# Attention: maxima dealt to the steps by TensorE's columns and VectorE's load, and the maxima rows split out of PSUM

## The chip, the cores and the metric

The kernel runs on one core of one Trainium2 chip. The metric is device time in microseconds (us), the median of several runs. Engines are named TensorE (PE in the rows, PEld its weight loads), VectorE (DVE), ScalarE (ACT), GpSimd (POOL) and SyncE (SP). Lines (L618) are lines of the kernel before.

## The reference

A transformer layer with the norm behind each part, in float32, on x of 2 x 2048 x 1024:

```
qkv = x @ w_qkv.T + b_qkv          # 32 query heads, 8 key/value heads, 32 wide
q, k = rope(q), rope(k)            # each key/value head serves 4 query heads
scores = q k^T / sqrt(32), causal  # 2048 x 2048 per head
out = softmax(scores) v
x = layernorm(x + out @ w_o.T + b_o)
x = layernorm(x + ffn(x))          # 16 groups of 64: gelu(t @ up) @ down on permuted columns
```

The softmax is the exact one: each query's largest score is taken off before the exponential.

## The kernel before

Four stages follow each other: `project` (queries, keys, values and rope), `attend`, `mix` (output projection and first norm) and `feed` (the rest). The change lies in `attend`, from about 585 to 2840 us.

`attend` works on 16 *pairs* p, each one batch and one key/value head with its four query heads (`GRP`). Queries are cut in four chunks c of 512 (`CH`), keys in tiles kt of 128. A *step* is one (c, kt) with kt up to the diagonal: 40 steps a pair (`NSTEP`), numbered 0 to 39 in the order of `STEPS`: (0,0) to (0,3), (1,0) to (1,7), (2,0) to (2,11), (3,0) to (3,15). So step 16 is (2,4), step 19 is (2,7), step 32 is (3,8).

In a step TensorE makes, for the four heads, the scores with keys on the partitions (`scores`, line 683, into one of three banks of `ps_s`), the values of two steps before (`values`, line 694), and in even steps the row sums of a pair of steps (`pair_sums`, line 705). ScalarE takes the exponential out of PSUM (line 532), GpSimd masks the diagonal blocks (line 575) and adds two steps' probabilities (line 591, SBUF operands on both sides) for the row sums.

Because keys lie on the partitions, the queries' maxima must be there before a chunk's scores: two extra rows of `q_st` hold minus the maximum in two parts (a rounded one and the rest), against rows of ones in `k_st`, so that the score matmul itself subtracts it. The maxima are found one pair ahead, in *units*: a unit (j, t, g) is a matmul of 128 queries by up to 512 keys (line 673, into one of three banks of `ps_m`), which VectorE reduces: line 618 for a whole group of keys, line 614 (adds a causal table out of SBUF and takes the maximum) for the one on the diagonal, 128, 256, 384 or 512 columns wide. After the last unit of chunk c VectorE *finishes* it (`finish`): line 626 reduces the parts to `neg_max` (128 x 16), line 628 rounds it into `max_halves[:, 0]`, line 630 subtracts that from `neg_max` into `max_halves[:, 1]`. Five units later comes the unit ("rows", c), the *turn*: TensorE transposes `max_halves` into a bank of `ps_m` (line 663), VectorE copies it to `max_rows` (line 638), and SyncE stores both halves into `q_st` (line 462). The turn of chunk 3 is the last of the 164 units and comes right after the last diagonal one:

```
        if c:
            mine.insert(ROWS_AFTER, ("rows", c - 1))
        units += mine
    return units + [("rows", CPB - 1)]
```

The order is written out by hand. Each engine runs its list in order. The units of pair p + 1 are dealt to steps 20 to 39 of pair p and steps 0 to 19 of pair p + 1 (`LEAD` = 20); those of pair 0 up to `EARLY` run before the first step. `units_before(place)` says how many units lie ahead of a place in that turn of 40 steps (place 0 is step 20, place 39 is step 19). Inside a step the units are interleaved with the four scores:

```
                for j in range(GRP if x < TOTAL else 0):
                    scores(x, j)
                    upto = -(-len(ns) * (j + 1) // GRP)
                    for n in ns[done:upto]:
                        unit(p, n)
                    done = upto
```

and the values and row sums of the step stand behind them. A unit waits until VectorE has released its bank (`m_used`), a score matmul until ScalarE has read the bank three scores before (`exp_done`). The turn waits for its three VectorE operations (`max_step`).

Of the kernel before, what the change touches and what calls it, by code (L numbers as in the profile page):

```python
# [26 lines left out]
F32 = mybir.dt.float32  # L27
F32R = mybir.dt.float32r
# [3 lines left out]
AX = mybir.AxisListType  # L32

P = 128
# [4 lines left out]
CH = 512  # L39
NCH = T // CH  # L40
CPB = S // CH
# [7 lines left out]
DMA = 16  # L49
# [251 lines left out]
GRP = H // KV  # L301

STEPS = [(c, kt) for c in range(CPB) for kt in range((c + 1) * CH // P)]
NSTEP = len(STEPS)
# [4 lines left out]
SB, MB = 3, 3  # L309
TPC = CH // P  # L310
ROWS_AFTER = 5
LEAD = 20
LAG = 2
# [16 lines left out]
NUNIT = len(UNITS)  # L330


def units_before(place):

    width = [CH - max(kt * P - c * CH, 0) for c, kt in STEPS]
    width = width[LEAD:] + width[:LEAD]
    return NUNIT if place == NSTEP else (NUNIT - 1) * sum(width[:place]) // sum(width[:-1])


EARLY = units_before(NSTEP - LEAD)
# [28 lines left out]
def attend(nc, qk_halves, v_keys, identity, w_o, perm, wo_hi, wo_lo, att_o, att_l, att_inv):  # L371
    with ExitStack() as ctx:
        def sb(name, shape, dt):
            return ctx.enter_context(nc.sbuf_tensor(name, shape, dt))

        def sem(name):
            return ctx.enter_context(nc.semaphore(name))
# [12 lines left out]
        scratch = sb("scratch", [P, MB, CH], F32)  # L390
        part_max = sb("part_max", [P, GRP, QT, CPB], F32)
        neg_max = sb("neg_max", [P, GRP, TPC], F32)
        max_halves = sb("max_halves", [P, 2, GRP, TPC], F32R)
        max_rows = sb("max_rows", [2 * GRP * TPC, P], F32R)
        sums = sb("sums", [P, CH], F32)
        wo_rows = sb("wo_rows", [P, KT], I32)
        wo_in = probs[:, 0:4, :, :].rearrange("p r h c -> p (r h c)").rearrange("p (k d) -> p k d", k=KT)
# [19 lines left out]
        l_stored = [sem(f"l_stored{i}") for i in range(2)]  # L417
        m_ready = sem("m_ready")
        m_used = sem("m_used")
        max_step = sem("max_step")  # L420
        rows_loaded = sem("rows_loaded")
        dve_passed = sem("dve_passed")
        block = ctx.enter_context(nc.Block())
# [18 lines left out]
        @block.sync  # L442
        def _(sp):
            def load_q(p, c):
                b, g = divmod(p, KV)
                heads = qk_halves[b, g * GRP:(g + 1) * GRP, :, :, c * CH:(c + 1) * CH]
                sp.dma_start(q_st[0:HD, c, :, :].bitcast(F32), heads[:, 0:2].rearrange("h v i t -> (v i) h t")).then_inc(q_loaded[c], DMA)
                sp.dma_start(q_st[HD:ROWS, c, :, :].bitcast(F32), heads.rearrange("h v i t -> (v i) h t")).then_inc(q_loaded[c], DMA)

            def load_kv(p):  # L450
                b, g = divmod(p, KV)
                head = qk_halves[b, g + H].rearrange("v i t -> (v i) t")
                sp.dma_start(k_st[0:2 * HD, p % 2, :].bitcast(F32), head).then_inc(kv_loaded[p % 2], DMA)
                sp.dma_start(k_st[2 * HD:ROWS, p % 2, :].bitcast(F32), head[0:HD, :]).then_inc(kv_loaded[p % 2], DMA)
                sp.dma_start(v_st[:, p % 2, :, :], v_keys[b, g]).then_inc(kv_loaded[p % 2], DMA)

            def load_rows(p, c):

                sp.wait_ge(m_used, p * NUNIT + UNITS.index(("rows", c)) + 1 + MB)
                for half in range(2):  # L460
                    first = half * GRP * TPC
                    sp.dma_start(q_st[ROWS + half:ROWS + half + 1, c, :, :].rearrange("a h (t q) -> a (h t) q", q=P).bitcast(F32),
                                 max_rows[first:first + GRP * TPC, :].bitcast(F32)).then_inc(rows_loaded, DMA)

            def store_o(x):
                p, c, _, _ = place(x)
                b, g = divmod(p, KV)
                n = p * CPB + c
                sp.wait_ge(o_copied, n + 1)
                sp.dma_start(att_o[b, g * GRP:(g + 1) * GRP, :, c * CH:(c + 1) * CH].rearrange("h d t -> (h d) t"),  # L470
                             o_sb[:, n % 2, :]).then_inc(o_stored[n % 2], DMA)

            def store_l(x):
                p, c, _, _ = place(x)
                b, g = divmod(p, KV)
                n = p * CPB + c
                sp.wait_ge(l_copied, n + 1)
                sp.dma_start(att_l[b, g * GRP:(g + 1) * GRP, c * CH:(c + 1) * CH], l_sb[0:P:HD, n % 2, :]).then_inc(l_stored[n % 2], DMA)

            sp.dma_start(wo_rows[:, :], perm).then_inc(wo_index_in, DMA)  # L480
            load_kv(0)
            load_q(0, 0)
            sp.dma_start(ident[:, :], identity).then_inc(ident_in, DMA)
            for c in range(1, CPB):
                load_q(0, c)
            for c in range(CPB):
                if step_of_rows(0, c) < 0:
                    load_rows(0, c)
            for x in range(TOTAL + SUM_LAG + 1):
                p, step = divmod(x, NSTEP)  # L490
                if x < TOTAL and step == 2 and p + 1 < NQ:
                    if p:
                        sp.wait_ge(pv_done, p * NSTEP)
                    load_kv(p + 1)
                if ends_chunk(x - 1) and (x - 1) // NSTEP + 1 < NQ:
                    sp.wait_ge(s_ready, GRP * x)
                    load_q((x - 1) // NSTEP + 1, place(x - 1)[1])
                for q in (p, p + 1):
                    for c in range(CPB):
                        if q < NQ and x and step_of_rows(q, c) == x - 1:  # L500
                            load_rows(q, c)
                if ends_chunk(x - LAG - 1):
                    store_o(x - LAG - 1)
                if ends_chunk(x - SUM_LAG - 1):
                    store_l(x - SUM_LAG - 1)
                if x == TOTAL // 2 + 10:
                    for i in range(2):
                        sp.wait_ge(l_stored[i], DMA * (NQ // B * CPB // 2))
                    sp.dma_start(sums[:, :], att_l[0].rearrange("h (q t) -> (h q) t", t=CH)).then_inc(sums_in, DMA)
                if x == TOTAL // 2 + 24:  # L510
                    sp.wait_ge(inverted, 1)
                    sp.dma_start(att_inv[0].rearrange("h (q t) -> (h q) t", t=CH), sums[:, :]).then_inc(inverses_out, DMA)
            for i in range(2):
                sp.wait_ge(o_stored[i], DMA * (NQ * CPB // 2))
                sp.wait_ge(l_stored[i], DMA * (NQ * CPB // 2))
            sp.wait_ge(inverses_out, DMA)
# [85 lines left out]
        def _(dve):  # L602
# [18 lines left out]

            def finish(p, c, n):

                done = (p * CPB + c) * 3
                dve.wait_ge(m_used, p * NUNIT + n + 1 + MB)
                dve.tensor_reduce(neg_max[:, :, :], part_max[:, :, c * TPC:(c + 1) * TPC, :], AX.X, ALU.max, negate=True).then_inc(max_step, 1)
                dve.wait_ge(max_step, done + 1)
                dve.tensor_copy(max_halves[:, 0, :, :], neg_max[:, :, :]).then_inc(max_step, 1)
                dve.wait_ge(max_step, done + 2)
                dve.tensor_tensor(max_halves[:, 1, :, :], neg_max[:, :, :], max_halves[:, 0, :, :].bitcast(F32),  # L630
                                  ALU.subtract).then_inc(max_step, 1)

            def rows(p, n):
                before = p * CPB + UNITS[n][1]
                if before:
                    dve.wait_ge(rows_loaded, ROW_LOADS * DMA * before)
                dve.wait_ge(m_ready, p * NUNIT + n + 1)
                dve.tensor_copy(max_rows[:, :], ps_m[0:2 * GRP * TPC, (p * NUNIT + n) % MB, 0:P]).then_inc(m_used, 1)

            def maxima(p, ns):  # L640
                for n in ns:
# [15 lines left out]
        def _(pe):  # L657
            def unit(p, n):
                bank = (p * NUNIT + n) % MB
                pe.wait_ge(m_used, p * NUNIT + n + 1)  # L660
                if UNITS[n][0] == "rows":
                    pe.wait_ge(max_step, (p * CPB + UNITS[n][1]) * 3 + 3)
                    pe.transpose(ps_m[0:2 * GRP * TPC, bank, 0:P], max_halves[:, :, :, :].rearrange("p a j t -> p (a j t)").bitcast(F32),
                                 ident[:, :]).then_inc(m_ready, 1)
                else:
                    j, t, g = UNITS[n]
                    c = t // TPC
                    if (j, t % TPC, g) == (0, 0, 0):
                        pe.wait_ge(q_loaded[c], (p + 1) * Q_LOADS * DMA)
                        if c == 0:  # L670
                            pe.wait_ge(kv_loaded[p % 2], (p // 2 + 1) * KV_LOADS * DMA)
                    w = min(CH, (t + 1) * P - g * CH)
                    pe.matmul(ps_m[:, bank, 0:w], q_st[0:ROWS, c, j, t % TPC * P:(t % TPC + 1) * P],  # L673
                              k_st[0:ROWS, p % 2, g * CH:g * CH + w], start=True, stop=True).then_inc(m_ready, 1)
# [761 lines left out]
```

## Time and profile before

| | |
|---|---|
| median of 3 runs | 3742.68 us (3742.08 to 3752.97) |
| the profiled execution | 3732.47 us, of which the span is 3730.7 |
| busy: TensorE, VectorE, GpSimd, ScalarE | 3423, 2172, 2160, 1682 us |
| attention stage | about 585 to 2840 us of the span |
| mean granted clock of TensorE | 0.958 |

How to read the rows below. [...] A stretch that is one step goes from the first score matmul of it to the first of the next. [...] A *groups* row gives line, engine, operation, tiles and shape, count, then busy us and mean ns of one, then idle us of the engine before them and what ended it. In a *timeline* row "x8" merges eight instructions, and "[1.76 <-DVE part_max L618]" is idle time before it and what ended it.

### The profile page before, as it was taken

What the parts mean: (1) busy time and instruction counts of PE and PEld (TensorE: products, weight loads), DVE (VectorE), ACT (ScalarE), POOL (GpSimd) and SP (SyncE); (2) the same over time, 40 slices, a digit from 0 to 9 for tenths busy, and PEclk for the clock granted to TensorE, in tenths of its full rate; (3) what the DMA queues carried; (4) which work ended last, traced back from release to release, by engine and by line L of the source; (5) the groups of instructions that cost most, each with busy time, mean ns of one, the idle gap of its engine ahead of it and who ended that gap; (6) DMA issues with size and microseconds to landing.
All of it is one profiled execution on the core that took longest, in us unless ns stands there. A gap on an engine that the chain in (4) does not pass through costs nothing. (4 is left out here: it accounts for less than half of the span.)

```text
span 3730.7 us, 50409 instructions
## 1 busy us (share of the span) xinstructions
PE 3423.1 (92%) x18396; PEld 1980.4 (53%) x18396; DVE 2172.3 (58%) x4524; ACT 1682.0 (45%) x3091; POOL 2160.0 (58%) x1523
## 2 busy tenths in 40 slices
PE   6999997999999999999999999999995888868995
PEld 5888884444444444444444444444442666744442
DVE  3232227676666666667667666666651566763544
ACT  2111101655655565555555555565563222224553
POOL 2444441666666666666676666666674555623676
PEclk9999996999999999999999999999997998989998
DMA  4444434111011011011011021011002445437752
GB/s 149 136 129 125 136 96 124 36 46 44 27 47 47 24 47 47 24 47 50 27 54 39 24 55 44 18 55 46 16 21 86 160 168 205 162 125 178 174 154 77
DMA packets 182759, 305.09 MB, mean 82 GB/s; under 512 B 47088, under 2 KB 55664, under 8 KB 180848
## 3 DMA queue, kind: packets, MB, share of 16 engines
q1 hardware_dynamic: 170864, 264.11, 24.4%
q0 software_dynamic: 11648, 37.76, 3.1%
q8 instruction: 146, 2.39, 0.3%
q14 instruction: 101, 0.83, 0.1%
HBM read 186.47 MB, written 114.29 MB: 81 GB/s over the span
## 5 line engine op out<-in xcount | busy, mean ns | idle before, releaser
L532 ACT ACTIVATE probs<-ps_s 128x512 f32<-128x512 f32 (+3 forms) x2560 | 1224.8, 534 | 829.5 <-PE ps_s L683 809.6
L591 POOL TENSOR_TENSOR pairs<-probs 128x1024 f32<-128x1024 f32 (+2 forms) x640 | 1227.9, 1939 | 622.5 <-ACT probs L532 622.5
L618 DVE TENSOR_REDUCE part_max<-ps_m 128x1 f32<-128x512 f32 x1536 | 959.8, 683 | 255.1 <-PE ps_m L673 251.1
L673 PE MATMUL ps_m<-k_st,q_st 96*128 96x512 f32 (+3 forms) x2560 | 961.0, 405 | 65.9 <-DVE part_max L618 40.7
L683 PE MATMUL ps_s<-q_st,k_st 98*128 98x512 f32 (+3 forms) x2560 | 993.1, 403 | 17.3 <-ACT probs L532 12.5
L683 PEld LDWEIGHTS ps_s<-q_st,k_st 98*128 98x128 f32 x2560 | 483.2, 191 | 541.3 <-issue 277.5
L614 DVE CUSTOM_DVE_ANT_0 scratch<-ps_m,causal 128x128 f32<-128x128 f32 (+3 forms) x1024 | 463.2, 488 | 404.9 <-PE ps_m L673 400.5
L673 PEld LDWEIGHTS ps_m<-k_st,q_st 96*128 96x128 f32 x2560 | 495.2, 194 | 338.9 <-DVE part_max L618 194.6
L694 PE MATMUL ps_o<-probs,v_st 128*32 128x512 f32 (+3 forms) x5120 | 611.5, 550 | 0.4 <-POOL probs L575 0.4
L705 PE MATMUL ps_l<-pairs,ones 128*32 128x512 f32 (+1 forms) x2560 | 307.9, 553 | 0.9 <-POOL pairs L591 0.9
L1109 PE MATMUL ps<-a_hi,wo_hi 128*128 128x512 f32 x512 | 214.2, 418 | 95.4 <-DVE a_lo L1071 93.7
L278 PE MATMUL ps_qk<-x_hi,w_hi 128*128 128x512 f32 x640 | 251.3, 393 | 31.9 <-DVE x_lo L231 24.0
L251 DVE SCALAR_TENSOR_TENSOR prod<-ps_qk,bqk,trig 128x512 f32<-128x512 f32 x160 | 109.1, 744 | 292.0 <-POOL halves L217 173.9
L278 PE MATMUL ps_qk<-x_lo,w_hi 128*128 128x512 f32 x640 | 250.6, 392 | 0.0
L278 PE MATMUL ps_qk<-x_hi,w_lo 128*128 128x512 f32 x640 | 250.5, 391 | 0.0
L575 POOL TENSOR_SCALAR_AFFINE_SELECT probs<-probs 128x512 f32<-128x512 f32 x256 | 159.3, 634 | 149.1 <-ACT probs L532 149.1
L204 ACT ACTIVATE halves<-prod 128x1024 fp32r<-128x1024 f32 x40 | 42.4, 1060 | 445.0 <-DMA qk_halves<-halves 310.8
L785 POOL TENSOR_TENSOR norm_total<-norm_total,z 128x512 f32<-128x512 f32 x96 | 140.5, 1463 | 137.5 <-DVE z L1049 112.0
L1109 PE MATMUL ps<-a_lo,wo_hi 128*128 128x512 f32 x512 | 206.3, 403 | 0.0
L1109 PE MATMUL ps<-a_hi,wo_lo 128*128 128x512 f32 x512 | 205.9, 402 | 0.0
L214 POOL TENSOR_TENSOR prod<-prod 128x512 f32<-128x512 f32 x40 | 80.3, 2009 | 208.0 <-DVE prod L251 208.0
L694 PEld LDWEIGHTS ps_o<-probs,v_st 128*32 128x32 f32 x5120 | 101.9, 109 | 145.3 <-ACT probs L532 92.0
(92 smaller groups left out, 3515.7 us busy)
## 6 DMA issues: line engine op xcount, KB each, us to landing
qk_halves<-halves SPq DMA_DIRECT2D x160, 256.0 KB
q_st<-qk_halves SPq DMA_DIRECT2D x64, 512.0 KB, 5.0
x_in<-x_chunks SPq DMA_DIRECT2D x8, 2048.0 KB, 11.6
q_st<-qk_halves SPq DMA_DIRECT2D x64, 256.0 KB, 3.5
att_o<-o_sb SPq DMA_DIRECT2D x64, 256.0 KB, 2.5
x_hi<-x_high SPq DMA_DIRECT2D x32, 512.0 KB, 4.9
x_lo<-z SPq DMA_DIRECT2D x32, 512.0 KB, 4.1
t_st<-x_hi SPq DMA_DIRECT2D x32, 512.0 KB, 11.5
```

The costliest lines, as they stand in the source:

```text
L278: ins = pe.matmul(ps_qk[:, j % 2 if u == 0 else (j + QK_PAIRS) % 2, part, :], w[:, k, cols], x[:, u, k, :], start=(i == 0), stop=(i == len ...
L532: act.activation(probs[:, x % RING, j, off:CH], ps_s[:, n % SB, off:CH], ACT.Exp, scale=HD ** -0.5).then_inc(exp_done, 1)
L575: pool.affine_select(out=diagonal, in_=diagonal, compare_op=ALU.is_ge, fill=0.0, base=0, pattern=[[0, GRP], [1, P]], channel_multiplier=-1 ...
L591: pool.tensor_tensor(pairs[:, x // 2 % 2, heads, off:CH], probs[:, (x - 1) % RING, heads, off:CH], probs[:, x % RING, heads, off:CH], ALU. ...
L614: dve.tensor_tensor_reduce(scratch[:, bank, 0:w], ps_m[:, bank, 0:w], causal[:, CH - w:CH], 1.0, LOWEST, ALU.add, ALU.max, part_max[:, j, ...
L618: dve.tensor_reduce(part_max[:, j, t, g:g + 1], ps_m[:, bank, 0:w], AX.X, ALU.max).then_inc(m_used, 1)
L673: pe.matmul(ps_m[:, bank, 0:w], q_st[0:ROWS, c, j, t % TPC * P:(t % TPC + 1) * P], k_st[0:ROWS, p % 2, g * CH:g * CH + w], start=True, sto ...
L683: pe.matmul(ps_s[:, n % SB, off:CH], k_st[0:ROWS + 2, p % 2, kt * P:(kt + 1) * P], q_st[0:ROWS + 2, c, j, off:CH], start=True, stop=True). ...
L694: ins = pe.matmul(ps_o[j * HD:(j + 1) * HD, off:CH], v_st[:, p % 2, kt, :], probs[:, x % RING, j, off:CH], start=(kt == 0), stop=ends_chun ...
L705: ins = pe.matmul(ps_l[j * HD:(j + 1) * HD, off:CH], ones[:, :], pairs[:, x // 2 % 2, j, off:CH], start=(kt == 1), stop=ends_chunk(x), ski ...
L785: pool.tensor_tensor(total, total, src[:, tile, :], ALU.add).then_inc(self.tallied, 1)
L1109: ins = pe.matmul(ps[:, m % 4, :], w[:, k, m * P:(m + 1) * P], a[:, k, :], start=(k == 0 and i == 0), stop=(k == KT - 1 and i == 2))
```

## The change

It does two things.

1. `units_before` deals the units in another way. Before: in proportion to the widths of the steps' scores, by count of units. After: each unit has a load (its columns plus 224 for a diagonal one, plus 144 for another; 512 for a turn), each step a number of columns that TensorE streams beside the units (scores, values and, in even steps, sums), and the loads are dealt in proportion to these columns. Worked out from both tables, units per step, from step 0: before 5 4 3 1 | 5 5 5 5 5 3 3 1 | 5 5 5 5 5 5 5 1 4 4 3 1 | 5 5 5 5 5 4 5 5 5 5 5 5 5 4 2 1; after 5 2 3 1 | 5 2 5 5 5 3 5 3 | 4 2 5 3 6 3 5 5 8 3 4 2 | 5 3 5 4 6 4 4 4 5 6 5 4 6 3 5 1 (bars between chunks). Step 19 had the turn of chunk 3 alone, and now has four diagonal units and that turn. `EARLY` goes from 83 to 87.

2. `finish` keeps only the reduction to `neg_max`. The turn transposes `neg_max` itself (16 rows), VectorE copies the rows out of PSUM rounded (`max_rows[:, 0]`) and then subtracts these from the same rows in PSUM into `max_rows[:, 1]`; the bank is released after the second. Semaphores `max_found` and `max_cut` take the place of `max_step`.

```diff
--- before.py
+++ after.py
@@ -330,13 +330,41 @@
 NUNIT = len(UNITS)
 
+def width_of(step):
+    c, kt = STEPS[step % NSTEP]
+    return CH - max(kt * P - c * CH, 0)
+
+
+def columns_beside(step):
+
+
+    sums = 0 if step % 2 == 1 else width_of(step - SUM_LAG)
+    return GRP * (width_of(step) + width_of(step - LAG) + sums)
+
+
+def load_of(unit):
+
+
+    if unit[0] == "rows":
+        return 512
+    j, t, g = unit
+    diagonal = g == t * P // CH
+    return min(CH, (t + 1) * P - g * CH) + (224 if diagonal else 144)
+
+
+LOADS = [0]
+for one in UNITS[:-1]:
+    LOADS.append(LOADS[-1] + load_of(one))
+BESIDE = [0]
+for place_in_turn in range(NSTEP):
+    BESIDE.append(BESIDE[-1] + columns_beside((place_in_turn + LEAD) % NSTEP))
+
+
 def units_before(place):
 
 
-    width = [CH - max(kt * P - c * CH, 0) for c, kt in STEPS]
-    width = width[LEAD:] + width[:LEAD]
-    return NUNIT if place == NSTEP else (NUNIT - 1) * sum(width[:place]) // sum(width[:-1])
+    return NUNIT if place == NSTEP else sum(load * BESIDE[NSTEP] <= LOADS[-1] * BESIDE[place] for load in LOADS[1:-1])
 
 EARLY = units_before(NSTEP - LEAD)
@@ -390,8 +418,7 @@
         scratch = sb("scratch", [P, MB, CH], F32)
         part_max = sb("part_max", [P, GRP, QT, CPB], F32)
         neg_max = sb("neg_max", [P, GRP, TPC], F32)
-        max_halves = sb("max_halves", [P, 2, GRP, TPC], F32R)
-        max_rows = sb("max_rows", [2 * GRP * TPC, P], F32R)
+        max_rows = sb("max_rows", [GRP * TPC, 2, P], F32R)
         sums = sb("sums", [P, CH], F32)
         wo_rows = sb("wo_rows", [P, KT], I32)
         wo_in = probs[:, 0:4, :, :].rearrange("p r h c -> p (r h c)").rearrange("p (k d) -> p k d", k=KT)
@@ -417,7 +444,8 @@
         l_stored = [sem(f"l_stored{i}") for i in range(2)]
         m_ready = sem("m_ready")
         m_used = sem("m_used")
-        max_step = sem("max_step")
+        max_found = sem("max_found")
+        max_cut = sem("max_cut")
         rows_loaded = sem("rows_loaded")
         dve_passed = sem("dve_passed")
         block = ctx.enter_context(nc.Block())
@@ -458,9 +486,8 @@
 
                 sp.wait_ge(m_used, p * NUNIT + UNITS.index(("rows", c)) + 1 + MB)
                 for half in range(2):
-                    first = half * GRP * TPC
                     sp.dma_start(q_st[ROWS + half:ROWS + half + 1, c, :, :].rearrange("a h (t q) -> a (h t) q", q=P).bitcast(F32),
-                                 max_rows[first:first + GRP * TPC, :].bitcast(F32)).then_inc(rows_loaded, DMA)
+                                 max_rows[:, half, :].bitcast(F32)).then_inc(rows_loaded, DMA)
 
             def store_o(x):
                 p, c, _, _ = place(x)
@@ -621,21 +648,18 @@
 
             def finish(p, c, n):
 
-                done = (p * CPB + c) * 3
                 dve.wait_ge(m_used, p * NUNIT + n + 1 + MB)
-                dve.tensor_reduce(neg_max[:, :, :], part_max[:, :, c * TPC:(c + 1) * TPC, :], AX.X, ALU.max, negate=True).then_inc(max_step, 1)
-                dve.wait_ge(max_step, done + 1)
-                dve.tensor_copy(max_halves[:, 0, :, :], neg_max[:, :, :]).then_inc(max_step, 1)
-                dve.wait_ge(max_step, done + 2)
-                dve.tensor_tensor(max_halves[:, 1, :, :], neg_max[:, :, :], max_halves[:, 0, :, :].bitcast(F32),
-                                  ALU.subtract).then_inc(max_step, 1)
+                dve.tensor_reduce(neg_max[:, :, :], part_max[:, :, c * TPC:(c + 1) * TPC, :], AX.X, ALU.max, negate=True).then_inc(max_found, 1)
 
             def rows(p, n):
                 before = p * CPB + UNITS[n][1]
                 if before:
                     dve.wait_ge(rows_loaded, ROW_LOADS * DMA * before)
                 dve.wait_ge(m_ready, p * NUNIT + n + 1)
-                dve.tensor_copy(max_rows[:, :], ps_m[0:2 * GRP * TPC, (p * NUNIT + n) % MB, 0:P]).then_inc(m_used, 1)
+                turned = ps_m[0:GRP * TPC, (p * NUNIT + n) % MB, 0:P]
+                dve.tensor_copy(max_rows[:, 0, :], turned).then_inc(max_cut, 1)
+                dve.wait_ge(max_cut, before + 1)
+                dve.tensor_tensor(max_rows[:, 1, :], turned, max_rows[:, 0, :].bitcast(F32), ALU.subtract).then_inc(m_used, 1)
 
             def maxima(p, ns):
                 for n in ns:
@@ -659,8 +683,8 @@
                 bank = (p * NUNIT + n) % MB
                 pe.wait_ge(m_used, p * NUNIT + n + 1)
                 if UNITS[n][0] == "rows":
-                    pe.wait_ge(max_step, (p * CPB + UNITS[n][1]) * 3 + 3)
-                    pe.transpose(ps_m[0:2 * GRP * TPC, bank, 0:P], max_halves[:, :, :, :].rearrange("p a j t -> p (a j t)").bitcast(F32),
+                    pe.wait_ge(max_found, p * CPB + UNITS[n][1] + 1)
+                    pe.transpose(ps_m[0:GRP * TPC, bank, 0:P], neg_max[:, :, :].rearrange("p j t -> p (j t)"),
                                  ident[:, :]).then_inc(m_ready, 1)
                 else:
                     j, t, g = UNITS[n]
```

## Rows read from the trace of the kernel before

**Rows 1.** The page, busy time of TensorE over the whole span.

```profile
PE 3423.1 (92%) x18396; PEld 1980.4 (53%) x18396; DVE 2172.3 (58%) x4524; ACT 1682.0 (45%) x3091; POOL 2160.0 (58%) x1523
```

**Rows 2.** Windows: pair 2 cut into its 40 steps; steps 17, 29, sum.

```profile
...
971.05:974.59 3.54, 3.54 (x21) 1.70 (x17) 2.77 (x5) 2.24 (x4) 0.58 (x1) 1.00 0.00 0
...
1010.71:1013.57 2.86, 2.86 (x20) 1.56 (x16) 2.00 (x8) 2.06 (x4) 0.10 (x1) 1.00 0.00 0
...
sum 136.67, PE 134.22 PEld 64.93 DVE 93.45 ACT 80.57 POOL 91.04; mean PE 3.36 PEld 1.62 DVE 2.34 ACT 2.01 POOL 2.28
```

**Rows 3.** Waits of the attention stage: total us, times, longest us.

```profile
...
PEld ps_s L683 <- ACT probs L532: 228.5, 401, 0.9
...
PEld ps_m L673 <- DVE part_max L618: 192.2, 522, 4.5
...
```

**Rows 4.** Windows: step 32 of pairs 0 to 14.

```profile
...
1021.69:1029.45 7.76, 6.00 (x29) 2.15 (x26) 5.73 (x8) 2.39 (x4) 4.13 (x2) 0.78 0.02 3
...
1295.28:1305.85 10.57, 6.55 (x29) 2.74 (x25) 8.06 (x9) 2.39 (x4) 4.06 (x2) 0.68 0.01 2
...
sum 131.60, PE 93.82 PEld 35.58 DVE 97.57 ACT 35.60 POOL 61.63; mean PE 6.25 PEld 2.37 DVE 6.50 ACT 2.37 POOL 4.11
```

**Rows 5.** Windows: step 16 of pairs 0 to 14.

```profile
...
sum 66.03, PE 66.03 PEld 29.43 DVE 47.94 ACT 33.73 POOL 63.07; mean PE 4.40 PEld 1.96 DVE 3.20 ACT 2.25 POOL 4.20
```

**Rows 6.** Timeline of step 32 of pair 2: start, us, engine, instruction, idle before.

```profile
...
1021.10 4.72 POOL L591 TENSOR_TENSOR pairs<-probs 128x1024 f32<-128x1024 f32 x2 [2.91 <-ACT probs L532]
1021.11 0.17 DVE L628 CAST max_halves<-neg_max 128x16 fp32r<-128x16 f32 x1
1021.32 2.21 DVE L630 TENSOR_TENSOR max_halves<-neg_max,max_halves 128x16 fp32r<-128x16 f32 x1
...
1024.18 0.50 PE L673 MATMUL ps_m<-k_st,q_st 96*128 96x512 f32 x1 [1.76 <-DVE part_max L618]
...
```

**Rows 7.** Groups by line and shape, 600 to 2900 us.

```profile
...
L614 DVE CUSTOM_DVE_ANT_0 scratch<-ps_m,causal 128x512 f32<-128x512 f32 x252 | 162.3, 687 | 82.4 <-PE ps_m L673 82.4
...
L614 DVE CUSTOM_DVE_ANT_0 scratch<-ps_m,causal 128x128 f32<-128x128 f32 x248 | 67.4, 290 | 84.5 <-PE ps_m L673 81.4 <-issue 0.3
...
L630 DVE TENSOR_TENSOR max_halves<-neg_max,max_halves 128x16 fp32r<-128x16 f32 x63 | 47.7, 757 | 2.2
...
L638 DVE CAST max_rows<-ps_m 32x128 fp32r<-32x128 f32 x63 | 17.2, 273 | 9.0 <-PE ps_m L663 8.9
...
```

**Rows 8.** Timeline of steps 18 and 19 of pair 4.

```profile
...
1249.28 0.68 DVE L614 CUSTOM_DVE_ANT_0 scratch<-ps_m,causal 128x512 f32<-128x512 f32 x1
...
1251.84 0.22 DVE L626 TENSOR_REDUCE neg_max<-part_max 128x16 f32<-128x64 f32 x1
...
1252.65 0.27 PE L663 MATMUL ps_m<-ident,max_halves 128*32 128x128 f32 x1
...
1254.29 1.06 PE L694 MATMUL ps_o<-probs,v_st 128*32 128x512 f32 x8
1255.29 0.50 PE L683 MATMUL ps_s<-q_st,k_st 98*128 98x512 f32 x1
...
```

**Rows 9.** Timeline of step 31 of pair 4.

```profile
...
1291.57 0.50 PE L683 MATMUL ps_s<-q_st,k_st 98*128 98x512 f32 x1
...
1292.49 0.69 DVE L614 CUSTOM_DVE_ANT_0 scratch<-ps_m,causal 128x512 f32<-128x512 f32 x1 [1.47 <-PE ps_m L673]
...
```

**Rows 10.** Windows: step 19 of all 16 pairs.

```profile
...
sum 43.43, PE 40.03 PEld 14.26 DVE 7.18 ACT 33.04 POOL 0.00; mean PE 2.50 PEld 0.89 DVE 0.45 ACT 2.06 POOL 0.00
```

**Rows 11.** Windows: pair 8 around the reciprocal; step 32 of pair 2 after its wait.

```profile
...
1794.51:1799.83 5.32, 3.68 (x21) 1.70 (x17) 5.32 (x6) 2.28 (x4) 0.56 (x1) 1.00 0.00 0
1024.18:1029.45 5.27, 5.27 (x23) 1.86 (x24) 3.24 (x6) 1.79 (x3) 1.64 (x1) 0.68 0.02 5
...
```

**Rows 12.** Timeline of pair 8, behind the reciprocal.

```profile
...
1797.82 0.51 PE L673 MATMUL ps_m<-k_st,q_st 96*128 96x512 f32 x1 [1.64 <-DVE part_max L618]
...
```

**Rows 13.** Timeline of the start of the attention stage.

```profile
...
607.17 2.48 DVE L618 TENSOR_REDUCE part_max<-ps_m 128x1 f32<-128x512 f32 x4
...
```

## The prediction

> **What bounds the kernel now.** First the busy shares of the page: TensorE is busy for 92% of the span, every other engine for 58% or less [rows 1]. This alone would say that only fewer matmuls help. But one pair of the attention stage, cut into its 40 steps, shows TensorE "busy" 134.2 of 136.67 us beside 93.5 us of VectorE [rows 2], and the list of waits has TensorE's weight loads waiting 192 us for plain maxima and 228 us for ScalarE's exponentials [rows 3]: matmul records overlap, so busy is not full. The steps themselves say where time lies. A pair's time is set by TensorE, which goes through its instructions in order: in each step a *phase* in which four score matmuls alternate with the step's units (matmuls for maxima), then the value matmuls and, in even steps, the row sums, both of constant length (the step at 1252.31 has its values at 1254.29 and ends at 1255.29 [rows 8]: 1.00 us). Only the phase can change.
>
> One step stands out: step 32 of a pair, (c, kt) = (3, 8). Over the 15 pairs in which it carries units it takes 131.60 us together, 7.76 in the usual case and 10.57 in five of them [rows 4]; step 16, with as many wide units, takes 66.03 over the same 15 pairs, 4.40 each [rows 5]. The timeline inside shows why. VectorE finishes the maxima of chunk 1 (line 626), and then its subtraction on line 630, on 16 elements, is recorded with 2.21 us while GpSimd runs its adds on line 591, which began just before; TensorE idles 1.76 us for a bank [rows 6]. Over all chunks line 630 has a mean of 757 ns [rows 7]; the cast on line 628 ahead of it, of the same size, has 0.17 here [rows 6]. The five long ones have 8.06 us of VectorE in the step where the others have 5.73 [rows 4]: there the cast waits as well.
>
> **The change part by part.**
>
> *The split of the maxima out of PSUM.* It removes lines 628 and 630 and adds, at the turned rows, a second operation: a subtraction that reads PSUM and one SBUF operand. No row shows this exact operation. Its nearest rows are the copy of 128 columns out of PSUM on line 638, mean 273 ns, and the masked maximum over 128 columns, which reads PSUM and an SBUF table, 290 ns [rows 7]. I take 0.29 us plus a gap of 0.04; the removed pair costs 0.35 us unhindered. So VectorE's own time is even; what goes is the wait. That the new operation doesn't wait for GpSimd I take from the masked maximum: over all 1024 of them, at four widths, with GpSimd adding beside them throughout, the 512-column ones have 687 ns and the 128-column ones 290 with no excess in the mean [rows 7], while the subtraction of two SBUF operands has 2.21 in step 32 and a mean of 757. With the wait gone step 32 should be like step 16: 131.60 - 66.03 = **65.6 us less**. The bound below is the same with the waits kept (0); above, some tenths in other steps, since chunk 2's subtraction waits a little too, in a place where VectorE has slack: nothing counted.
>
> [...]
>
> The transpose now has 16 stationary columns in place of 32 and the same 128 moving ones; the two row DMAs have the same sizes and rows: nothing for both. The turn waits for one operation in place of three.
>
> *The units of step 19.* By the new table the first 39 places of a turn deal out 159 of the 164 units; the last place, step 19, now gets five: the four diagonal ones of the last query tile **and** the turn of chunk 3's rows. Before, it had the turn alone, and the four diagonal ones lay in step 18 ahead of that step's values and sums. The turn needs the finish, the finish the four maxima, and TensorE stands in order before the turn, with the values of step 19 and everything after queued behind it. The length: a first diagonal unit starts on VectorE 0.92 us after its step's first score matmul (1291.57 to 1292.49 [rows 9]); from the first of four diagonals to the finish takes 1249.28 to 1251.84, and the finish 0.22 [rows 8]: 0.92 + 2.56 + 0.22 = 3.70. With 0.1 for the release (an estimate) and 0.27 for the turn [rows 8], the values start at about 4.05 and the step ends at 5.05; before, it took 43.43 / 16 = 2.71 [rows 10]. So **16 x 2.34 = 37.4 us more**. Bounds: 2.0 if the diagonals start at once, 2.6 with one more release: 32 to 42. The rows' DMA is hidden in both: it is wanted in step 24.
>
> *The other 38 steps.* Five units are where a unit starts to cost: step 17 with five wide units takes 3.54, step 29 with four 2.86 [rows 2], step 19 with none 2.71. The first four hide behind the exponentials (the fourth score matmul waits for the first exponential), a fifth costs 0.68, and a sixth waits for one more VectorE operation, 0.62 (four in 2.48 [rows 13]). By the new table steps 5, 13, 17 and 25 fall from five units (each counts the turn) to two or three: -0.85 each, -3.4. Steps 15, 27, 31, 35 and 30 fall from five to three or four: -0.68 each, -3.4. Steps 1, 24 and 37 get less: about -0.9. Together -7.7 us a pair. Against it steps 16, 28 and 36 get six, and 33 six narrow ones: +2.0; steps 10, 38, 22, 11 and 23, whose scores are narrow and hide less, get 1 to 3 more, 4.6 us of VectorE of which I let 0.34 a step find idle time: +2.9; step 20 goes from four narrow ones to eight, two widths: +1.1; steps 0, 2, 26, 29 and 34 get wider ones: +1.6. Together +7.6. So the rest of the new deal is worth **nothing**, in my sum. Its bounds: the units moved off the eased steps take 12.9 us of VectorE a pair, of which 2.5 went to step 19 and 10.4 to the loaded ones. If all of that showed, +10.4 - 7.7 = +2.7 a pair, +41 us; if only half did, -2.5 a pair, -38 us. I stay at 0 since both ends are counted from the same rows.
>
> *The start.* The units made before the first step go from 83 to 87, on VectorE's pace there: 4 x 0.62 = **+2.5 us** [rows 13].
>
> Sum: -65.6 + 37.4 + 0 + 2.5 = **-25.7 us**, on the profiled execution's 3732.5: 3706.8. The median of the timed runs is 3742.7, 10.2 above that execution. If this is a few more pairs with both waits (each some 2.9 more: 10.57 against 7.7), it goes with them; if it lies elsewhere, it stays. I take half: **3712**.
>
> **Rivals.**
>
> 1. *The clock falls behind the new wait.* [...] Step 19 will idle some 1.7 us, with eight matmuls close ahead of it, where step 32 had two. Against it: after 1.64 us idle behind a reciprocal the clock stayed at 1.00 [rows 11, 12]. If it falls in all pairs: 16 x 1.6 = +26, 3738, no change. Chance 0.15. [...]
>
> 2. *Slower: the loaded steps show all they get.* If six units in a step stall on the three banks and nothing of it is hidden, the +41 above comes, with part of the clock loss (step 16 and step 28 would then idle too): +25 to +30 net, 3765. It decides from +1.7 us a pair over my sum. For it: three banks hold only three units over values and sums. Against it: 1.85 us of values and sums is three units' VectorE time. Chance 0.06.
>
> 3. *The new deal gains.* Each step gets VectorE work in proportion to TensorE's columns. If the waits for maxima (192 us [rows 3]) shrink by a fifth beside step 19's loss, -38: 3675. For it: odd steps were the ones that VectorE held. Against: TensorE issues units in the phase alone, which is no longer in even steps. Chance 0.14.
>
> 4. *The wait only moves.* If the new subtraction waits for GpSimd as line 630 does, the bank is held for 2.2 us in step 32 as before, and step 19's cost comes on top: 3742 + 30 = 3770. Chance 0.03.
>
> **How the numbers follow.** My forecast, 3690 to 3731, has 0.62. With the rivals the range that leaves out 2 in 10 is 3685 to 3738: the bounds of step 19 (5 either way), half of the bounds of the other steps (20), and the 10 us between execution and median. A measurement of this kernel can tell 0.3%, 11 us, from no change. Faster by more than that (under 3731.5): the forecast nearly whole and rival 3, 0.76. Within: rival 1 and a little of the forecast, 0.17. Slower: rivals 2 and 4, 0.07.
>
> **What would show it.** In the changed kernel step 32 takes 4.3 to 4.5 us with the clock at 1.00, and no VectorE operation at the turn exceeds 0.35 us; if one is 2 us long, rival 4. Step 19 takes 5.0 us, with TensorE idle some 1.7 us before the turn, and the clock there tells of rival 1. Steps 5, 13, 17 and 25 take 0.6 to 0.9 less, steps 10, 20, 28 and 38 some 0.7 to 1.1 more, and the sum over the 40 steps of a pair is 133.5 to 137. The forecast is wrong if step 19 is not longer (then the gain is near 60), or if the sum of the other 38 is off by more than 1.2 us a pair.

## The result: 3711.8 us, and the profile after

The changed kernel takes 3711.78 us (median of 4 runs, 3704.45 to 3718.43) against 3742.94 before: ratio 0.991, 95% interval 0.9885 to 0.9935. The forecast was 3712, between 3685 and 3738. The profiled execution took 3711.86, span 3710.1. The total came out as forecast; two of its terms did not, and the total hides it, because they nearly cancelled and a correction for the median made up the rest.

The page has the busy shares of before to within a point [rows 1]. The groups by line and shape show the two new operations at the turn (busy us, mean ns | idle before): neither is held, and of the 63 subtractions none takes more than 0.28 us, though 31 lie wholly inside one of GpSimd's adds. Busy time by engine:

```profile
PE 3422.6 (92%) x18396; PEld 1997.3 (54%) x18396; DVE 2128.3 (57%) x4460; ACT 1664.0 (45%) x3091; POOL 2160.8 (58%) x1523
```

The groups:

```profile
...
L662 DVE TENSOR_TENSOR max_rows<-ps_m,max_rows 16x128 fp32r<-16x128 f32 x63 | 17.6, 279 | 2.2
L660 DVE CAST max_rows<-ps_m 16x128 fp32r<-16x128 f32 x63 | 17.3, 275 | 22.4 <-PE ps_m L687 22.4
...
```

Step 32 over pairs 0 to 14, the counterpart of [rows 4]: 65.99 us where it was 131.60, the clock at 1.00 in each. A *windows* row, in the rows before the prediction and below, gives a stretch (from:to, us from the span's start), its length, the busy time of TensorE's matmuls, its weight loads, VectorE, ScalarE and GpSimd, each with its count of instructions, the mean granted TensorE clock (1.00 is full speed), the DMA share and GB/s; the row "sum" adds up all stretches.

```profile
...
sum 65.99, PE 65.99 PEld 27.92 DVE 52.62 ACT 33.56 POOL 65.61; mean PE 4.40 PEld 1.86 DVE 3.51 ACT 2.24 POOL 4.37
```

Step 19 over the same pairs is 81.94 us ([rows 10] has all 16 pairs, 2.71 each). A pair with the clock at 1.00 throughout, one where it falls, and the sum:

```profile
...
971.64:976.69 5.05, 3.59 (x21) 1.60 (x17) 3.31 (x11) 2.28 (x4) 2.17 (x2) 1.00 0.00 0
1106.49:1112.52 6.03, 4.58 (x22) 1.65 (x18) 3.31 (x11) 2.28 (x4) 3.15 (x3) 0.82 0.00 0
...
sum 81.94, PE 60.08 PEld 24.27 DVE 49.65 ACT 34.07 POOL 38.56; mean PE 4.01 PEld 1.62 DVE 3.31 ACT 2.27 POOL 2.57
```

Step 20, right behind it, in a quiet pair, in the disturbed pair just shown (mean clock 0.50 over the step), and the sum:

```profile
...
707.45:712.14 4.69, 4.45 (x33) 2.22 (x29) 2.56 (x16) 2.17 (x4) 3.41 (x3) 1.00 0.02 4
...
1112.52:1120.00 7.48, 7.48 (x33) 3.66 (x29) 2.68 (x16) 2.39 (x4) 2.40 (x2) 0.50 0.02 4
...
sum 90.54, PE 89.16 PEld 45.32 DVE 39.46 ACT 34.41 POOL 44.68; mean PE 5.94 PEld 3.02 DVE 2.63 ACT 2.29 POOL 2.98
```

The timeline of step 19 in pair 2 shows the wait itself: the first of four diagonal maxima 0.92 us into the step, the finish at 975.13, the turn behind 1.44 us of idle time, the values only then. GpSimd adds from 974.77 on, and the subtraction at 976.20, with one operand out of PSUM, takes 0.28 beside it.

```profile
...
971.64 0.50 PE L707 MATMUL ps_s<-q_st,k_st 98*128 98x512 f32 x1
...
972.56 0.69 DVE L641 CUSTOM_DVE_ANT_0 scratch<-ps_m,causal 128x512 f32<-128x512 f32 x1 [1.46 <-PE ps_m L697]
...
974.77 4.69 POOL L618 TENSOR_TENSOR pairs<-probs 128x1024 f32<-128x1024 f32 x2 [2.88 <-ACT probs L559]
...
975.13 0.22 DVE L652 TENSOR_REDUCE neg_max<-part_max 128x16 f32<-128x64 f32 x1
975.50 0.27 PE L687 MATMUL ps_m<-ident,neg_max 128*16 128x128 f32 x1 [1.44 <-DVE neg_max L652]
975.70 1.06 PE L718 MATMUL ps_o<-probs,v_st 128*32 128x512 f32 x8
...
976.20 0.28 DVE L662 TENSOR_TENSOR max_rows<-ps_m,max_rows 16x128 fp32r<-16x128 f32 x1
...
```

Pair 2 cut into its steps, the counterpart of [rows 2]: step 17 (three units in place of five), step 29, and the sum, 134.85 where it was 136.67.

```profile
...
964.41:967.25 2.84, 2.84 (x20) 1.41 (x16) 1.89 (x3) 2.06 (x4) 0.07 (x1) 1.00 0.00 0
...
1007.09:1010.09 3.00, 3.00 (x20) 1.58 (x16) 2.13 (x5) 2.06 (x4) 0.23 (x1) 1.00 0.00 0
...
sum 134.85, PE 132.44 PEld 65.26 DVE 91.23 ACT 79.33 POOL 91.11; mean PE 3.31 PEld 1.63 DVE 2.28 ACT 1.98 POOL 2.28
```

So over the 15 pairs: step 32 gives back 65.6 us; step 19 takes 15 x 2.34 = 35.1 by its wait; the clock takes (81.94 - 15 x 5.05) + (90.54 - 15 x 4.69) = 26.4 (it falls in nine of these pairs, and in the sixteenth); and since the 15 pairs shrank by 21.7 in all (2068.1 to 2046.4, from the first score of pair 0 to that of pair 15), the other 38 steps gave back the difference, 17.6. The span shrank by 20.6; the medians lie 31 apart because before's profiled execution is 10 us under its median and after's is at its own.

### The profile page after: what moved, and what is told of

Read it like the earlier page. It is cut to its first block and busy times, and to the rows that moved or that the text cites. A ratio compares the mean times of both kernels' runs of the same rounds, so it can differ in the third digit from the quotient of the medians.

```text
span 3710.1 us, 50345 instructions
## 1 busy us (share of the span) xinstructions
PE 3422.6 (92%) x18396; PEld 1997.3 (54%) x18396; DVE 2128.3 (57%) x4460; ACT 1664.0 (45%) x3091; POOL 2160.8 (58%) x1523
```

## Experiments

Two theories stood: (A) the split frees VectorE from waiting for GpSimd, the deal as a whole costs, by step 19 and the clock behind it; (B) the deal, which moved the finish of chunk 1 (in pair 2 to 1015.7 us, ahead of GpSimd's adds at 1016.8), is what gained.

**The split alone** (`split_alone`: the old `units_before` in the changed kernel).

```diff
...
-    return NUNIT if place == NSTEP else sum(load * BESIDE[NSTEP] <= LOADS[-1] * BESIDE[place] for load in LOADS[1:-1])
+    width = [CH - max(kt * P - c * CH, 0) for c, kt in STEPS]
+    width = width[LEAD:] + width[:LEAD]
+    return NUNIT if place == NSTEP else (NUNIT - 1) * sum(width[:place]) // sum(width[:-1])
```

> The old deal with the new split of the maxima. Theory (the split takes away a wait of VectorE for GpSimd, the deal costs by its step 19): step 32 takes 4.40 us in all pairs as step 16 does, no clock fall in the stage, steps 0 to 39 of a pair add up to 133.4 us; 65.6 us less than before, 3677 us: faster than the changed kernel. Rival (the gain of the change comes from the deal, which moved the finish of chunk 1 ahead of GpSimd's adds): the total stays within 15 us of 3743, and the deal alone has what was gained.

3662.0 against 3754.4 before on the same chip, ratio 0.9758 (0.9741 to 0.9774). Behind the first two steps of the stage the clock falls in none of the pairs (1.00 from 645 to 2771 us); step 32, then pair 2 as a whole:

```profile
...
sum 66.03, PE 64.73 PEld 27.86 DVE 52.93 ACT 32.59 POOL 61.76; mean PE 4.32 PEld 1.86 DVE 3.53 ACT 2.17 POOL 4.12
```

```profile
...
sum 133.53, PE 132.81 PEld 64.48 DVE 90.67 ACT 80.44 POOL 90.99; mean PE 3.32 PEld 1.61 DVE 2.27 ACT 2.01 POOL 2.27
```

(A) holds: half of the change is worth more than the whole.

**The deal alone** (`deal_alone`: the new `units_before` in the kernel before).

> The new deal with the old split (cast and subtraction out of SBUF). In the changed kernel the finish of chunk 1 comes at 1015.7 us of the span, 1.1 us ahead of GpSimd's adds at 1016.8, and that of chunk 3 at 975.1, 0.4 us behind the start of adds that last 4.7. Theory (the cast and the subtraction wait only while GpSimd adds): step 32 takes 4.4 us with the old split too, and step 19, where the turn now stands right behind the finish, is 2.0 to 4.4 us longer than the 5.05 of the changed kernel: 16 x 2.0 to 4.4, 32 to 70 us, and more clock falls: 3750 to 3795 us. Rival (the two operations wait wherever they stand): step 32 keeps 7.8 to 10.6 us, 3800 or more. Rival (the wait has another cause than GpSimd): step 19 takes 5.4 us, step 32 4.4, 3718.

3819.5, ratio 1.0176 (1.0159 to 1.0193): above the 3750 to 3795 of the theory, in the range of its first rival, whose long step 32 did not come. Step 32 lost its wait with the old split too, since the finish now came ahead of the adds (in pair 2 at 1041.94, the adds at 1043.04); and step 19, whose finish comes into them, has it twice. The sums are step 32, step 19 and step 20:

```profile
...
sum 67.76, PE 66.65 PEld 26.03 DVE 53.39 ACT 34.18 POOL 65.59; mean PE 4.44 PEld 1.74 DVE 3.56 ACT 2.28 POOL 4.37
```

```profile
...
sum 151.59, PE 68.52 PEld 24.87 DVE 105.63 ACT 34.07 POOL 72.92; mean PE 4.57 PEld 1.66 DVE 7.04 ACT 2.27 POOL 4.86
```

```profile
...
sum 109.80, PE 109.59 PEld 53.98 DVE 40.13 ACT 35.72 POOL 9.51; mean PE 7.31 PEld 3.60 DVE 2.68 ACT 2.38 POOL 0.63
```

Step 19 of pair 2:

```profile
...
992.84 4.63 POOL L619 TENSOR_TENSOR pairs<-probs 128x1024 f32<-128x1024 f32 x2 [2.88 <-ACT probs L560]
...
993.21 0.22 DVE L654 TENSOR_REDUCE neg_max<-part_max 128x16 f32<-128x64 f32 x1
993.46 1.75 DVE L656 CAST max_halves<-neg_max 128x16 fp32r<-128x16 f32 x1
995.24 2.26 DVE L658 TENSOR_TENSOR max_halves<-neg_max,max_halves 128x16 fp32r<-128x16 f32 x1
997.65 0.37 PE L691 MATMUL ps_m<-ident,max_halves 128*32 128x128 f32 x1 [5.52 <-DVE max_halves L658]
...
```

The cast ends and the subtraction ends where GpSimd's two adds end (995.2, 997.5), while the reduction ahead of them, with one operand in SBUF too, takes its 0.22 us inside the adds: the wait goes with the adds and with the kind of operation, not with the place. So in the changed kernel the wait of step 32 is removed twice over, by the split and by the deal, and the split is what keeps it out of step 19. The wait itself came out inside the expected 2.0 to 4.4 us (TensorE idles 5.52 where it idled 1.44); the clock (a mean of 0.74 or less in step 19 of 14 of the 15 pairs, 0.50 to 0.52 in step 20 of 14) made the rest, 1.0 us more in step 19 and (109.80 - 15 x 4.69) = 39.5 us over 15 pairs in step 20.

**The turn apart** (`turn_apart`: the new rule over the 39 places before step 19).

```diff
-    return NUNIT if place == NSTEP else sum(load * BESIDE[NSTEP] <= LOADS[-1] * BESIDE[place] for load in LOADS[1:-1])
+    return NUNIT if place == NSTEP else sum(load * BESIDE[NSTEP - 1] <= LOADS[-1] * BESIDE[place] for load in LOADS[1:])
```

> The changed kernel with all units but the last turn dealt by the same rule over the 39 places before step 19, which has the turn alone again. Theory (step 19 costs 2.4 us by TensorE's wait for the four diagonal units, and 1.8 more by the clock that falls behind it): step 19 back at 2.7 us, no half clock behind it, step 20 at 4.7; the four units cost some 1.9 us a pair where they go: 3712 - 38 - 26 + 30 = 3678 us. Rival (the wait only moves to step 18 or the next finish, or the deal is bad as a whole): 3700 to 3715. Rival (the units are free elsewhere): 3648.

3696.7, ratio 0.9846 (0.9829 to 0.9862), between theory and first rival. Step 19 is back at 2.7 and step 20 at 4.7 (the first two sums), and behind the start of the stage the half clock came once, in step 18 of pair 8 (7.32 us at a mean clock of 0.53, where the others take 4.41 at 1.00). But the deal over 39 places costs the other steps 3.0 us a pair: more than the 2.34 of the wait that went, less than wait and clock together (35.1 + 26.4 over 15 pairs, 4.1 a pair). Step 32 (the third sum) shows one place, with seven units, the turn among them, in place of five: 79.79 over 15 pairs, 5.32 each.

```profile
...
sum 40.71, PE 37.44 PEld 12.96 DVE 8.34 ACT 30.98 POOL 0.32; mean PE 2.50 PEld 0.86 DVE 0.56 ACT 2.07 POOL 0.02
...
sum 70.51, PE 67.17 PEld 33.33 DVE 38.28 ACT 32.59 POOL 69.52; mean PE 4.48 PEld 2.22 DVE 2.55 ACT 2.17 POOL 4.63
...
sum 79.79, PE 75.18 PEld 31.14 DVE 53.33 ACT 34.27 POOL 66.21; mean PE 5.01 PEld 2.08 DVE 3.56 ACT 2.28 POOL 4.41
```

The rule itself is at a loss against the old one, with no wait at the turn: 3697 against 3662.

**A filler before the turn** (`filler`), to price the clock alone.

```diff
                 if UNITS[n][0] == "rows":
+                    if n == NUNIT - 1:
+                        for _ in range(5):
+                            pe.matmul(ps_m[:, bank, :], q_st[0:ROWS, CPB - 1, 0, 0:P], k_st[0:ROWS, p % 2, 0:CH], start=True, stop=True)
                     pe.wait_ge(max_found, p * CPB + UNITS[n][1] + 1)
```

> The changed kernel with five more matmuls of 512 columns ahead of the turn of chunk 3, into the bank that the turn then overwrites; they fill TensorE's idle time in step 19 and take nothing off its wait. Theory (in 9 of 15 pairs the clock falls behind this wait and makes steps 19 and 20 up to 1.0 and 2.8 us longer, 26 us in all): step 20 takes 4.7 us in all pairs, the granted clock stays at 1.00, step 19 keeps 5.05 to 5.2: 3712 - 26 + 2 = 3688 us. Rival (the half clock has another cause): clock and time as in the changed kernel, 3712. Rival (the filler holds up the turn): step 19 at 5.5 or more, 3695 to 3705.

3686.0, ratio 0.9818 (0.9802 to 0.9835), as expected: 80 more matmuls, and the kernel is 26 us faster with the same wait. Step 19, then step 20, over 15 pairs, clock 1.00 in all:

```profile
...
sum 74.58, PE 73.62 PEld 36.91 DVE 49.65 ACT 34.10 POOL 31.26; mean PE 4.91 PEld 2.46 DVE 3.31 ACT 2.27 POOL 2.08
```

```profile
...
sum 70.47, PE 67.26 PEld 33.29 DVE 38.38 ACT 32.65 POOL 52.64; mean PE 4.48 PEld 2.22 DVE 2.56 ACT 2.18 POOL 3.51
```

(81.94 - 74.58) + (90.54 - 70.47) = 27.4 us in the two steps, against 26 between the medians (on two chips).

**Deals without proportion** (`even`, `even_list`, both with the new split).

```diff
...
+    return NUNIT if place == NSTEP else (NUNIT - 1) * place // (NSTEP - 1)
```

```diff
...
+DEAL = [6, 5, 4, 3, 4, 6, 3, 4, 4, 4, 4, 4, 4, 4, 6, 4, 4, 4, 4, 4,
+        4, 3, 4, 3, 4, 4, 4, 6, 4, 4, 4, 5, 4, 4, 4, 5, 4, 4, 4, 1]
...
+    return sum(DEAL[:place])
```

> The new split with a deal that gives each of the first 39 places of a turn the same number of units, four or five, and the last place the turn of chunk 3. Theory (up to four units hide behind the exponentials of a step whatever its columns, the fifth and sixth cost 0.6 to 0.7 us each, so that any deal in proportion to widths or columns loses): a pair takes 129 us where the old deal takes 133.4 and the new one 134.5 without clock falls: 3662 - 16 x 4.2 = 3595 us. Rival (a step takes what TensorE's columns or VectorE's load in it need, so that proportional deals are best): 3690 or more.

> The new split with a written list of units per place: four in most, five or six where the units are narrow ones, three where a narrow step meets wide ones, one (the turn) in the last. Theory: some 1.5 us a pair under the even deal, 3570 to 3580 us. Rival (what is left over four units is not where time lies): the same as the even deal within 10 us.

3616.1, ratio 0.9667 (0.9643 to 0.969), and 3576.5, ratio 0.9564 (0.9539 to 0.9589). The even deal came 21 us above what was expected, the list as expected. Pair 2 in the one and in the other:

```profile
...
sum 130.17, PE 129.34 PEld 65.32 DVE 90.73 ACT 78.44 POOL 91.25; mean PE 3.23 PEld 1.63 DVE 2.27 ACT 1.96 POOL 2.28
```

```profile
...
sum 127.70, PE 127.09 PEld 65.33 DVE 90.39 ACT 77.81 POOL 91.18; mean PE 3.18 PEld 1.63 DVE 2.26 ACT 1.95 POOL 2.28
```

VectorE's work is nearly the same in all four with the new split (90.4 to 91.2 us a pair). What differs is where the units lie: the old deal has five in 25 of 40 steps, the even one in seven. The rows below are steps 8 and 11 of pair 2, first with the old deal (`split_alone`, five units and one), then with the even one (four in each): a wide even step gains 0.47 us by the fifth unit that it loses, a narrow step takes 0.58 for the three that it gets.

```profile
...
931.24:935.64 4.40, 4.40 (x30) 1.96 (x26) 3.08 (x5) 2.25 (x4) 4.40 (x2) 1.00 0.00 0
...
941.47:943.28 1.81, 1.71 (x17) 0.87 (x13) 0.43 (x2) 0.89 (x4) 1.81 (x2) 1.00 0.00 0
...
```

```profile
...
926.05:929.98 3.93, 3.93 (x29) 1.86 (x25) 2.48 (x4) 2.07 (x4) 3.93 (x2) 1.00 0.00 0
...
936.43:938.82 2.39, 2.36 (x21) 1.30 (x17) 1.70 (x6) 0.94 (x4) 2.09 (x4) 1.00 0.07 7
...
```

The list has more than four in seven steps too, but puts them by the width of units and steps. Both beat both kernels.

**Two spare subtractions** with two SBUF operands, to show what holds VectorE: first right behind the finish (`spare_sub`), then one unit later (`spare_late`), both on the split alone (the edit is that of the second).

```diff
+                if n == CPB * TPC * (CPB - 1) + 1:
+                    for half in range(2):
+                        dve.tensor_tensor(spare[:, half, :, :], part_max[:, :, 0:TPC, 0], part_max[:, :, 0:TPC, 1], ALU.subtract)
```

> The new split with the old deal (3662 us), and two spare subtractions of 16 elements with two SBUF operands behind the finish, whose results nobody uses and which wait for nothing. Theory (a subtraction of two SBUF operands waits while GpSimd adds out of SBUF): one or both take 2.2 us and more in step 32, which takes 7.6 to 10.6 us in place of 4.40, and the total 3715 to 3760. Rival (in the kernel before, the wait was for the cast's result or the rounded store): both take 0.18 us throughout, step 32 4.4 to 4.8, and the total 3662 to 3672.

3666.7: the rival's number. But the trace says why: in step 31 all 30 started 9 to 113 ns ahead of the recorded start of the adds and got through; in step 4, where some came into shorter adds, they took up to 770 ns and ended with the add.

```profile
...
L627 DVE TENSOR_TENSOR spare<-part_max x128: 172/180/770, 594.7 to 2708.5; 128x16 f32<-128x16 f32 x128
...
```

> The spare subtractions of the run before stood 0.1 us around the start of GpSimd's adds and mostly got through. Here the two stand one unit later, behind the first maximum of chunk 2, some 0.6 us into the 4.7 us in which GpSimd adds; the new split and the old deal else. Theory (a subtraction of two SBUF operands is held while GpSimd adds): the two take 1.7 to 4.2 us together in step 32, which takes 6 to 9 us in place of 4.40; 3662 + 15 x 2 to 5, that is 3690 to 3735. Rival (no hold; the wait in the kernel before was for the cast): both 0.18 us, step 32 4.4 to 4.7, 3662 to 3668.

One execution at 3754.7, more than the 3690 to 3735 expected, and as slow as before on this chip (3748.5): all that the split had gained is lost again. Two operations on 16 elements take 4.22 us, and step 32, with a mean clock of 0.67 to 0.82, takes 154.71 over 15 pairs, 10.3 each.

```profile
...
1024.79 4.66 POOL L591 TENSOR_TENSOR pairs<-probs 128x1024 f32<-128x1024 f32 x2 [2.94 <-ACT probs L532]
...
1025.27 4.22 DVE L621 TENSOR_TENSOR spare<-part_max 128x16 f32<-128x16 f32 x2
...
1030.15 0.79 PE L674 MATMUL ps_m<-k_st,q_st 96*128 96x512 f32 x1 [3.57 <-DVE part_max L618]
...
```

```profile
...
sum 154.71, PE 101.14 PEld 36.44 DVE 115.12 ACT 35.82 POOL 61.20; mean PE 6.74 PEld 2.43 DVE 7.67 ACT 2.39 POOL 4.08
```

They wait for no result and nobody waits for theirs, so a data dependence is out; two operands in SBUF and GpSimd's adds are what is left.

**Repeats** (`before_again`, `after_again`, `split_again`).

> The kernel before once more, unchanged, for its profile on this chip: the split alone gained 92 us against the timed runs of before (3754) but 72 against its profiled execution. Theory (the number of pairs in which the cast waits too differs between executions, five of 15 in the profile, and each costs 2.9 us more): an execution of 3750 has 9 to 12 such pairs, and all other steps as before. Rival (the difference lies outside the attention stage or in other steps): again about five such pairs.

An execution at 3735.2, with seven pairs of 10.6 us and more in step 32 in place of five, and all other steps together the same to 0.3 us in 15 pairs. The sum of step 32 is 138.24 where it was 131.60 [rows 4]:

```profile
...
sum 138.24, PE 95.97 PEld 36.31 DVE 102.17 ACT 35.60 POOL 61.47; mean PE 6.40 PEld 2.42 DVE 6.81 ACT 2.37 POOL 4.10
```

So that number does differ between executions. The traces show what goes with it: the cast and the adds start at the same moment. Pair 4 of before, below, has the cast held; pair 2 [rows 6], with the same distance to a hundredth, has it through.

```profile
...
1294.69 4.65 POOL L591 TENSOR_TENSOR pairs<-probs 128x1024 f32<-128x1024 f32 x2 [2.92 <-ACT probs L532]
1294.70 2.38 DVE L628 CAST max_halves<-neg_max 128x16 fp32r<-128x16 f32 x1
...
```

By the trace's nanoseconds, over both executions, the 18 casts that got through started 3 to 5 ns behind the adds' recorded start and the 12 that were held 5 to 19 ns behind it. An execution of 3750 was not seen, and what makes it is open: the step sums give the split alone 66 to 73 us, the timed runs 86 to 92.

> The changed kernel unchanged, beside the split alone on the same chip. Theory: 3705 to 3725 us, 45 to 60 above the split alone, by the sum of the profiles (step 19 and its clock against the eased steps).

> The split alone once more. Its first timing gained 92 us against before, where the step sums give 66 to 73. Theory (before has more pairs with both waits in some executions and chips): 3655 to 3665 us again, and before between 3735 and 3757, so that the gain lies between 73 and 95. Rival (a chip's effect on the new kernel too): 3675.

3713.8 and 3663.0 on one chip, where before took 3748.5 (ratios 0.9915, 0.9898 to 0.9932, and 0.9781, 0.9763 to 0.9799): with the new split, the deal costs 51 us. The clock again falls, to 0.50, in 10 of the 16 pairs of the changed kernel, not all of them the same ones (pairs 1 and 5 in place of 3 and 7).

## Why the prediction was right, point by point

- *What bounds the stage*: right. TensorE in its order, a phase of variable length and constant values and sums: in `split_alone`, which has the deal of before, every step but 5 and 32 keeps its median length over 15 pairs to 0.02 us.
- *The split*: -65.6 us forecast, -65.6 measured in step 32 of the profiles, and the mechanism is the one forecast (`deal_alone`, `spare_late`); the new subtraction took 279 ns where 290 was taken. What the forecast did not see is that the deal alone would have taken that wait away too, and brought it back in step 19.
- *Step 19*: 5.05 us forecast, 5.05 measured at full clock. With 0.92 us to the first diagonal and 3.7 to the end of the finish, the sum from rows of other steps held; TensorE idles 1.44 us before the turn where some 1.7 was taken.
- *The other 38 steps*: 0 forecast, -17.6 us measured (-1.17 a pair, just inside the 1.2 at which the forecast was to be called wrong), inside the bounds of 38 below and 41 above. By medians of the 15 pairs, the eased steps 5, 13, 17 and 25 gave 0.95, 0.84, 0.71 and 0.64 (forecast 0.85 each). Loaded steps: 11 and 23 took nothing and 0.03 for two units and one more; steps 16, 36 and 28 took 0.45, 0.48 and 0.75 for a sixth unit where 0.62 was taken; step 20 took the 1.1 forecast, at full clock. In sum the eased steps gave 7.2 us a pair (7.7 forecast) and the loaded ones took 6.4 (7.6 forecast): the loaded sizes were too high in the main.
- *The start*: +2.5 us forecast; the first score comes at 643.0 us before and at 643.3 after. Between executions it lies 3 us apart (640.4 to 643.6 with 83 units made early, 643.3 to 645.3 with 87), so two profiles can't settle this term; the means are 2.5 apart, as forecast.
- *The clock*: left out of the sum and put down as a rival with 0.15 and +26 us. It is the step that failed: the clock fell behind step 19 in 10 of 16 pairs, and cost 26.4 us in the first 15. The argument against the rival, 1.64 us of idle time behind a reciprocal at full clock, did not carry over to step 19, where 1.44 us was enough; why six pairs escape is open. The rival's +26 came out by luck too: 16 falls of 1.6 us were taken, and nine falls took 2.9 each, 3.8 in the worst pair, most of it in step 20, where the rival, priced by step 32 alone, had nothing. No run shows the 1.6 us as such; 5.27 us at a mean clock of 0.68 [rows 11] would make it 5.27 x 0.32 = 1.7, an estimate that takes all of TensorE's work there to go with the clock. With the idle time filled (`filler`) the clock stayed at 1.00 in steps 19 and 20 of all 15 pairs.
- *What holds VectorE*: that an operation with one operand out of PSUM is not held, and one with both in SBUF is, was borne out by `deal_alone` and by `spare_late`: the new subtraction, with one operand in SBUF, took 0.28 us beside the adds, those with two up to 2.37. The cast has one SBUF operand and was held all the same (1.75 us in `deal_alone`, 2.37 to 2.38 in five pairs of before), as the prediction read it from the five long pairs of step 32 [rows 4].
- *The median against the execution*: half of 10.2 us, 5.1, was taken on top of 3706.8, and none of it came: the median of after is its profiled execution. That execution took 3711.9, 5.1 more than summed, since +26.4 by the clock and -17.6 in the other steps nearly cancel. So the hit to a few tenths is luck, though the split and the wait of step 19 came as forecast.
- *The chances*: rivals 2 and 4 have 0.06 and 0.03, and the sentence on a slower result has 0.07 for both.

## What to carry to other kernels

Deal side work by what each further piece costs in its place, not in proportion to the engine's total. Here four units cost a wide step little (2.87 us with four in step 29, 2.70 with the turn alone in step 19) and a fifth 0.47 to 0.68, so an even deal (ratio 0.9667 to before) beats both proportional ones (0.9758 and 0.9915), though it costs the narrow steps something. That the four hide behind ScalarE's exponentials is argued from the order of the code; no run shows it. When two edits come together, run each alone: here, on one chip, one gained 92 us and the other lost 65. A producer right ahead of its consumer in an in-order queue makes the queue wait: here it cost 2.34 us a pair, and in 10 of 16 pairs a granted clock of 0.50 behind it as well.

## What the runs showed of the hardware

- An idle of 1.44 us on TensorE, with matmuls close on both sides, was followed by a granted clock of 0.50 in 10 of 16 pairs (a mean of 0.50 to 0.85 over step 20 in nine of the first 15) and by 1.00 in the other six of the same kernel; with five matmuls in the idle time it stayed at 1.00.
- A VectorE subtraction or cast of 16 elements a partition with all its operands in SBUF was held until GpSimd's add ended, up to 2.38 us for 0.18 us of work; a reduction out of SBUF (0.22 us) and a subtraction with one operand in PSUM (0.28 us) were not held beside such adds.
- A few nanoseconds lay between what got through and what was held: the 30 spare subtractions that started 9 to 113 ns ahead of the add's recorded start got through, and of the 30 casts that started just behind it those at 3 to 5 ns got through and those at 5 to 19 ns were held. With that, step 32 of the unchanged kernel takes 7.8 us in one pair and 10.6 in another.
